# Layer 0: feature-major queries and keys by DMA transposes from the third batch on

### What is the reference?

```python
B, T, C, H, hd = 8, 512, 256, 16, 16
q, k = rms(x @ wq.T), rms(x @ wk.T)           # per head, [B, T, H, hd]
q, k = rope(q), rope(k)
scores = einsum('bhtd,bhsd->bhts', q, k) / sqrt(hd) + 1.0
attn = softmax(scores, axis=-1)
y = einsum('bhts,bhsd->bhtd', attn, v)
```

### Which lines change?

For batches 0 and 1 nothing changes. From batch 2 on the jobs H0 to H3 are gone from TensorE and VectorE. In their place SyncE issues, one step after each 128-token block of `qkh` or `qkl` is written, four DMA transposes of 128 x 128 fp16 from that block into the feature tiles: 32 for a batch. The stores to DRAM follow five steps after the last block's slot, behind a wait for the transposes, and the next batch's first write of `qkh` and `qkl` waits for the transposes too. The number of feature tiles goes from two to four.

```diff
+    on_tensor = lambda name, n: name[0] != "H" or n < 2
+    jobs = {slots_of(name, n)[-1]: (name, n) for name in names for n in range(B) if on_tensor(name, n)}
...
-            return tr_first[i - 2] if n == 0 and i >= 2 else tile("tr", n)[i % 2]
+            return tr_first[i - 2] if n == 0 and i >= 2 else tile("tr", n)[i if n >= 2 else i % 2]
...
+            def turn_tokens(n, tt, src, first_, done_s):
+                if tt == 0:
+                    for s in (kh_st, qh_st, kl_st, ql_st):
+                        sp.wait_ge(s, 16 * n)
+                for i in range(2):
+                    for f in range(FT):
+                        o = (C, 0)[i] + f * 128
+                        sp.dma_start(features(n, first_ + i)[:, f, tt * 128:tt * 128 + 128], src[:, tt, o:o + 128], transpose=True
+                                     ).then_inc(done_s, 16)
...
                         n = at(p, f"H{i}", late=2)
-                        if n is not None:
+                        if n is not None and n < 2:
                             sp.wait_ge(*out(f"H{i}", n))
+                            store_features((KH, QH, KL, QL)[i], n, features(n, i))
+                    for tt in range(TT):
+                        n = at(p, "HI", tt, late=1)
+                        if n is not None and n >= 2:
+                            sp.wait_ge(qk_high, TT * n + tt + 1)
+                            turn_tokens(n, tt, qkh, 0, turn_high)
+                        n = at(p, "LOW", tt, late=1)
+                        if n is not None and n >= 2:
+                            sp.wait_ge(qk_low, TT * n + tt + 1)
+                            turn_tokens(n, tt, qkl, 2, turn_low)
+                    for i in range(4):
+                        n = at(p, ("HI", "LOW")[i // 2], TT - 1, late=5)
+                        if n is not None and n >= 2:
+                            sp.wait_ge((turn_high, turn_low)[i // 2], 16 * 4 * TT * (n - 1))
                             store_features((KH, QH, KL, QL)[i], n, features(n, i))
...
-                if n >= 1 and tt == 0:
+                if n >= 3 and tt == 0:
+                    pool.wait_ge(turn_low, 16 * 4 * TT * (n - 2))
+                elif n >= 1 and tt == 0:
                     pool.wait_ge(*done("H3", n - 1))
...
-                            if n >= 1 and tt == 0:
+                            if n >= 3 and tt == 0:
+                                act.wait_ge(turn_high, 16 * 4 * TT * (n - 2))
+                            elif n >= 1 and tt == 0:
                                 act.wait_ge(*done("H3", n - 1))
...
-        tr_ = [sb(f"tr{k}", [128, FT, T], F16) for k in range(2 if L0 else 4)]
+        tr_ = [sb(f"tr{k}", [128, FT, T], F16) for k in range(4)]
```

More of the change, by code:

```diff
@@ L171, in attention @@
     names = ["T0", "T1", "QK0", "QK1", "QK2", "QK3", "V0", "V1", "YT0", "YT1"] + (["H0", "H1", "H2", "H3", "P0", "P1"] if L0 else [])
-    jobs = {slots_of(name, n)[-1]: (name, n) for name in names for n in range(B)}
+    on_tensor = lambda name, n: name[0] != "H" or n < 2
+    jobs = {slots_of(name, n)[-1]: (name, n) for name in names for n in range(B) if on_tensor(name, n)}
     begun = {slots_of(name, n)[0]: (name, n) for name in names for n in range(B) if len(slots_of(name, n)) == 2}
-    assert len(jobs | begun) == B * len(names) + len(begun)
+    assert len(jobs | begun) == B * len(names) - (4 * (B - 2) if L0 else 0) + len(begun)
     for p in begun:
@@ L225, in attention @@
         kh_st, qh_st, kl_st, ql_st = (sem(n) for n in ("kh_st", "qh_st", "kl_st", "ql_st"))
+        turn_high, turn_low = sem("turn_high"), sem("turn_low")
         qk_ld, row_ld = [sem(f"qk_ld{k}") for k in range(2)], [sem(f"row_ld{k}") for k in range(2)]
```

### What does the profiler show before the change?

How to read it: one execution, slowest core, us unless ns; L and a number is a source line. 1 busy time by engine, 2 the same in 40 slices (tenths; PEclk the granted TensorE clock), 3 DMA queues, 4 the chain that set the end, 5 groups by cost and what they waited for, 6 DMA issues and landing times. The chain is left out here.

```text
span 2003.6 us, 29490 instructions
## 1 busy us (share of the span) xinstructions
PE 1815.8 (91%) x10344; PEld 754.1 (38%) x10344; DVE 1313.3 (66%) x2598; ACT 1150.8 (57%) x1553; POOL 660.1 (33%) x918
## 2 busy tenths in 40 slices
PE   4789999998979999999999997899999996699998
PEld 3323333332224444444444443233333222355554
DVE  5488888888743544535535533788888883767674
ACT  4268878876743433324324332587778776566674
POOL 5667677762120000000000022243333311354542
PEclk8689999999989999999999998899999997799999
DMA  3345544444261000000001003333333303433420
GB/s 117 64 92 122 135 122 121 107 110 114 80 232 69 22 22 1 22 11 11 22 1 48 11 21 64 64 64 75 74 75 64 64 12 115 135 126 96 146 64 32
DMA packets 119619, 147.63 MB, mean 74 GB/s; under 512 B 19779, under 2 KB 102838, under 8 KB 117430
## 3 DMA queue, kind: packets, MB, share of 16 engines
q1 hardware_dynamic: 119478, 145.79, 27.5%
HBM read 100.34 MB, written 45.14 MB: 73 GB/s over the span
## 5 line engine op out<-in xcount | busy, mean ns | idle before, releaser
L853 DVE TENSOR_REDUCE A_M<-A_SM 128x1 f16<-128x512 f32 x1024 | 654.2, 684 | 133.1 <-PE A_SM L1068 130.7
L624 ACT ACTIVATE A_P<-A_ST 128x1024 f32<-128x1024 f32 x512 | 524.0, 1026 | 162.3 <-PE A_ST L1084 155.4
L1068 PE MATMUL A_SM<-A_KT,A_QS 48*128 48x512 f16 x1024 | 351.9, 395 | 47.7 <-DVE A_M L853 39.8
L1619 PE MATMUL B_PA<-B_Hh,B_wh 128*128 128x512 f16 x1024 | 388.1, 379 | 3.1 <-DVE B_Hl L1584 3.1
L1619 PE MATMUL B_PA<-B_Hl,B_wh 128*128 128x512 f16 x1024 | 388.1, 379 | 0.0
L1538 ACT ACTIVATE B_af<-B_PA,B_sv 128x512 f32<-128x512 f32 x192 | 132.0, 688 | 357.1 <-PE B_PA L1619 356.9
L1084 PE MATMUL A_ST<-A_QS,A_KT 49*128 49x512 f16 x1024 | 297.5, 383 | 2.2 <-DMA A_QS<-A_rows 1.7
L1101 PE MATMUL A_AV<-A_P,A_V 128*32 128x512 f32 x2048 | 272.8, 605 | 4.2 <-ACT A_P L624 3.6
L1068 PEld LDWEIGHTS A_SM<-A_KT,A_QS 48*128 48x128 f16 x1024 | 83.5, 93 | 431.7 <-DVE A_M L853 383.9
L1582 DVE TENSOR_SCALAR B_Hh<-B_af 128x512 f16<-128x512 f32 x128 | 62.8, 491 | 278.7 <-ACT B_af L1538 278.7
L1333 POOL TENSOR_TENSOR B_hl<-B_hf,B_hh 128x512 f16<-128x512 f32 x14 | 16.2, 1156 | 506.4 <-ACT B_hh L1349 506.4
(11 more groups left out here) (362 smaller groups left out, 3223.4 us busy)
## 6 DMA issues: line engine op xcount, KB each, us to landing
D_w_st<-in_we_dram SPq DMA_DIRECT2D x16, 1024.0 KB, 5.0
qk<-A_tr SPq DMA_DIRECT2D x58, 256.0 KB, 2.5
A_KT<-qk SPq DMA_DIRECT2D x96, 128.0 KB, 5.0
A_QS<-qk SPq DMA_DIRECT2D x96, 128.0 KB, 4.6
A_w_st<-in_w_ffn_dram SPq DMA_DIRECT2D x32, 352.0 KB, 3.4
A_QS<-A_rows SPq DMA_DIRECT2D x512, 0.5 KB
w_hi<-A_f_hi SPq DMA_DIRECT2D x32, 176.0 KB, 3.5
w_lo<-A_f_lo SPq DMA_DIRECT2D x32, 176.0 KB, 3.6
```

The costliest lines, as they stand in the source:

```text
L624: nc.scalar.activation(P[:, st, 2 * pair:2 * pair + 2, :], ST[:, u % 2, :, :], ACT.Exp, scale=1.0 / math.sqrt(HD)).then_inc(exp_s, 1)
L853: nc.vector.tensor_reduce(M[G % 2][:, o:o + 1], SM[:, n % 2, :], AX, ALU.max, negate=True).then_inc(max_s, 1)
L1068: nc.tensor.matmul(SM[:, n % 2, :], QS[b % 2][r, 2 * g + pair, tt * 128:tt * 128 + 128], KT[b % 2][r, 2 * g + pair, :], start=True, stop=T ...
L1619: ins = nc.tensor.matmul(out, a, c, start=start and kt == 0 and n_ == 0, stop=stop and kt == kts[-1] and n_ == len(ops) - 1)
```

### How fast was the old version?

| what | value |
|---|---|
| median of three runs | 2005.58 us |
| the profiled execution's own time; its span | 2005.26 us; 2003.6 us |
| TensorE, VectorE, ScalarE, GpSimd busy, whole span | 91%, 66%, 57%, 33% |
| TensorE, VectorE, ScalarE, GpSimd busy, 240 to 310 us (layer 0's attention) | 67.38, 63.10, 59.29, 49.05 of 70 us |
| granted TensorE clock there | 1.00 of full |
| DMA engines' share, 240 to 310 us | 0.54 |
| row maxima on VectorE, 240 to 440 us | 223 at 683 ns; 64 a batch, so a batch takes 57.4 us |

### Did it help?

The kernel now needs 7.8% more time.

| what | value |
|---|---|
| before, median of four runs | 2005.65 us (2001.74 to 2007.69) |
| after, median of four runs | 2160.88 us (2154.94 to 2167.84) |
| ratio after / before | 1.0778, 95% interval 1.0740 to 1.0816 |
| the profiled execution after; its span | 2154.94 us; 2153.2 us |
| one batch of layer 0's attention | 57.4 us before; 64 / 149 x 200 = 85.9 us after (149 row maxima in 240 to 440 us) |

The kernel became 155 us slower, about 26 us for each of the six batches that are turned by DMA (155 / 6); in the window of the table a batch took 28.5 us more.

What follows compares the result with a forecast made beforehand. It took TensorE to limit layer 0's attention, with added issues overfilling SyncE's queue: some 11 us lost and 2.5 us won a batch, six times, about +50 us on 2005.65 us, so 2055 us, range 1988 to 2140 us.

Steps and rivals of the forecast that it cites:

- Where TensorE is the limit, and what leaves it: Layer 0's attention: TensorE busy 67.38 of 70 us; removing the turning jobs gives 2.5 us a batch, at best 15 us.
- The price of an issue: SyncE's queue: a transposing issue, in no row, was estimated at 1 us, 32 of them a batch.
- the dearest row: SyncE's queue before: a small row DMA holds it 5.39 / 8 = 0.67 us, against 0.44 us for a plain store.
- a sum of +115 us: SyncE's queue at the skill's 1309 ns a transpose: 37 + 42 = 79 us a batch, about +115 us.
- The sum: SyncE's queue: 37 + 32 = 69 us against 57.4 us a batch; 11 us lost, 2.5 won, six times, about +50 us.
- Which wait ends last: Last two token blocks: 16 issues between row-DMA bursts some 14 us apart; row maxima come late and TensorE waits.
- The way to the other side: An issue at a store's 0.44 us: no row DMA late, most of 15 us gained, about 1993 us; chance of faster 0.34.

### Why was the prediction right in direction and too small?

**The main cause.** The stage became bound by SyncE, which issues every DMA in program order. Each of the 32 DMA transposes a batch holds its queue for 1.23 us. The row DMAs are the 8 small ones for each group of heads that carry the row maxima into `QS`. Adding the rows of the queue's timeline between two bursts of them one batch apart (308.6 to 393.9 us after, 306.4 to 364.7 us before) gives, in us:

| held by | before | after |
|---|---|---|
| transposes | 0 | 41.8 |
| row DMAs (32) | 21.6 | 22.3 |
| all others (30 and 31) | 12.3 | 17.1 |
| sum | 33.9 | 81.2 |
| waits, and gaps between the rows | 24.4 | 4.1 |
| length of the batch | 58.3 | 85.3 |

Of one row before, only the two issues are counted, 0.33 us each; the 3.1 us between them are a wait:

```profile
330.43 3.77 SPq L308 DMA_DIRECT2D A_w_st<-in_w_ffn_dram  x2
```

The 24 us that the queue had to spare before are gone, and the batch is as long as its queue, but for 4 us of small gaps and waits. The runs show it twice: with the transposes merely added to the kernel before, which kept its turning jobs, it took 2168.51 us (one run), as long as the change; and with the same bytes in 8 issues a batch instead of 32 the change took 2010.83 us.

**Where TensorE is the limit, and what leaves it.** The prediction took TensorE to bound the stage, and 2.5 us a batch, 15 us in all, as the most that the removal gives. With nothing turning the halves and the queue left as it was, the kernel took 1996.44 us, 8 us less (3 to 13): the term was right in kind and about twice too large. With the change's own order of the queue and no transposes it took 2004.88 us: the order alone, in which the queue stops until each block of the halves is written and stores later, cost about as much. And where the queue binds, little or nothing is given back: with the turning jobs kept and the transposes added one run took 2168.51 us, and with the jobs removed it was 2160.88 us (2154.94 to 2167.84). The prediction should not have subtracted the whole 2.5 us there.

**The price of an issue: the largest of the terms that failed.** The prediction said that no row had it, that it should be dearer than the dearest row of 0.67 us since 128 x 128 elements are reordered, and took 1 us. It is 1.23 us, and with the longer ones among them 41.8 us a batch, not 32. That reordering makes an issue dearer holds, as a plain copy of the same block took 0.60 us; but the number of elements does not set the price, as an issue with four times as many took as long. The Trainium skill, "VectorE: DVE Perf Modes", section "The three transpose paths", gives 1309 ns for a DMA transpose of 128 x 128; by that the prediction had a sum of +115 us. The trace agrees within 6%, and has this as time on the issuing queue; the landing, from issue until the data have arrived, takes 2.3 us. So the Trainium skill's figure was the better one, but with it too the sum ends at 2121 us, 40 us short.

**The sum.** It set 37 + 32 = 69 us of queue work against 57.4 us and came to about +50 us; its own terms, 11.6 us lost and 2.5 us won six times, give 55. In the batch of the table 85.3 us were measured. The transposes took 9.8 us more than forecast. The other issues took 2.4 us more: 39.4 us, against 37 us in the forecast, which counted all of a batch that was not a wait; the issues alone had been 33.9 us before, so they grew by 5.5 us. Gaps and waits that are left, put at nothing, add 4.1 us, and the 2.5 us that had been subtracted are missing. That is 18.8 us a batch, 113 us for six such batches, against the 106 us by which the forecast was short.

**Which wait ends last.** The prediction said that 16 of the issues fall between two bursts of row DMAs some 14 us apart, so that the row maxima come late and TensorE waits for them. This held: in that place the bursts were 17.6 us apart before and 33.5 us after, and after each of TensorE's six long stops (one a batch, 16.5 to 17.9 us) a wait for row DMAs was the last to end. What it did not see is a second way. Between 240 and 540 us TensorE waited 25.2 us for row DMAs and 74.0 us for VectorE's maxima, which stood behind a reduce over GpSimd's split weights (76.0 us), and GpSimd stood behind weight stores that were issued after the transposes. The prediction looked at one customer of the queue; with the weight stores late too, the whole core stood for some 17.5 us at a time. How much this way adds beyond the row DMAs was not measured by itself.

**The way to the other side**, an issue as cheap as a store's 0.44 us, did not occur even for plain copies in place of the transposes: these took 0.60 us between SBUF tiles, and the kernel 2048.01 us. An issue is not priced by its bytes either: 1.23, 1.24 and 1.21 to 1.23 us for 128 x 128, 128 x 256 and 128 x 512.

### What carries over to other kernels?

Before work is moved to DMA, the issuing queue is to be counted like any engine: issues times their price, gaps, and the stops that stand in its order, against the free time that its waits show. That time could not be used up to the last here: about 20 us of added issues a batch, where 20.5 us were free, still cost 42 us as 32 plain copies and 45 us as 16 transposes of 128 x 256 (one run). Between SBUF tiles a transposing issue cost 1.23 us and a plain one 0.60 us, and the transposing one no more for a larger block, so few large transposes are the form to use: four in one took the loss from 155 us to 7. The Trainium skill, "DMA: Bandwidth & Descriptors", section "Rules for kernel authors", says to coalesce many small transfers into one large one; these runs agree, with 41.8 us of queue time a batch for 32 issues and 10 to 11 us for 8. Even then nothing was won: without any turning the change's order of the queue alone already took back the 8 us that TensorE and VectorE gave, and with the 8 issues the kernel came out 7 us slower than before.

### What did the runs show of the hardware that had not been expected?

The transposing issue's time did not grow from 32 to 128 KB. The landing grew less than the size (median 2.3 us for 128 x 128, 2.4 for 128 x 256; for 128 x 512 2.5 and 3.1 us for the two halves in 240 to 440 us, and 2.9 and 3.4 over the whole run).

A copy of 32 KB between SBUF tiles held the queue 0.60 us, where a store of 256 KB to DRAM held it 0.39 us.

TensorE's clock fell in the stops. The busy-time table after, in short stretches (length; PE, PEld, DVE, ACT, POOL busy; granted clock), shows the stop of 17.5 us: the granted clock goes from 1.00 to 0.50, from the upper to the lower of its two levels, in a stretch in which no compute engine works; it is still 0.50 when work has begun again (358 to 364 us) and 1.00 again from 372 us on.

```profile
340.00:346.00 6.00, 3.80 (x27) 0.78 (x25) 2.46 (x4) 3.24 (x5) 0.00 (x0) 1.00 0.13 27
346.00:352.00 6.00, 0.00 (x0) 0.00 (x0) 0.00 (x0) 0.00 (x0) 0.00 (x0) 0.61 0.56 168
352.00:358.00 6.00, 0.00 (x0) 0.00 (x0) 0.00 (x0) 0.00 (x0) 0.23 (x1) 0.50 0.60 161
358.00:364.00 6.00, 1.80 (x5) 0.33 (x5) 3.01 (x5) 1.02 (x1) 3.76 (x4) 0.50 0.58 206
364.00:372.00 8.00, 5.86 (x25) 1.52 (x26) 3.98 (x8) 3.35 (x6) 4.08 (x8) 0.55 0.75 246
372.00:380.00 8.00, 8.00 (x54) 2.15 (x52) 7.26 (x14) 7.08 (x10) 7.76 (x9) 1.00 0.50 68
```

A lone product of the row maxima took 0.60 us at the lower level, against 0.39 us before the stop. How much this adds to the kernel's time was not measured by itself; in this stretch it was the queue that set the length of the batch.
